# Adding gathered rows to a projection on TensorE instead of VectorE, in a graph network kernel

## The edit

Before the projection of a group, TensorE now multiplies the gathered rows of that group, all 8 x 64 columns at once, by the unit matrix into the PSUM bank of the projection, and the eight projections accumulate on it. ScalarE takes the relu from PSUM. VectorE no longer has a part in it, and the semaphore between VectorE and the other two is gone; TensorE waits for the gathers of a group before its product instead.

```diff
--- before.py
+++ after.py
@@ -378,7 +378,6 @@
         att_turned = sem("att_turned")
         att_ready = sem("att_ready")
         att_projected = sem("att_projected")
-        att_added = sem("att_added")
         att_relu = sem("att_relu")
         proj_in = sem("proj_in")
         turned = sem("turned")
@@ -787,15 +786,17 @@
                     last = nc.tensor.transpose(ps[0:F, ATT0 + j * P:ATT0 + (j + 1) * P], attr_ring[:, s, j, :], ident[:, :])
                 last.then_inc(att_turned, 1)
 
-            def project_attr(l, i, s, first=False):
+            def project_attr(l, i, s):
+
+                n = NPASS - 2 + l
+                m0 = MSG0 + BANK * (s % 2)
+                pe.wait_ge(gathered[s], i * (16 * GRP) + 16 * GRP * (ITERS * GATHERS.index(n) + 1))
+                nc.tensor.matmul(ps[:, m0:m0 + GRP * F], ident[:, :], msg_ring[:, s, 0:GRP * F], start=True, stop=False,
+                                 skip_group_check=True)
                 pe.wait_ge(att_ready, i * RING + (GPP * l + s + 1))
-                if not first:
-
-                    pe.wait_ge(att_added, i * RING + (GPP * l + s))
-                m0 = MSG0 + BANK * (s % 2)
                 for j in range(GRP):
                     last = nc.tensor.matmul(ps[:, m0 + j * F:m0 + (j + 1) * F], attrT[:, j * P:(j + 1) * P],
-                                            w_msge[l][:, :], start=True, stop=True, skip_group_check=True)
+                                            w_msge[l][:, :], start=False, stop=j == GRP - 1, skip_group_check=True)
                 last.then_inc(att_projected, 1)
 
             def run_pass(n):
@@ -805,7 +806,7 @@
                 if q.get("attr"):
                     l = n - (NPASS - 2)
                     turn_attr(l, 0, 0, first=(l == 0))
-                    project_attr(l, 0, 0, first=(l == 0))
+                    project_attr(l, 0, 0)
 
                     def steps(i, last=False):
                         for s in range(RING):
@@ -1085,8 +1086,9 @@
 
                 def steps(i, last=False):
                     for s in range(RING):
-                        act.wait_ge(att_added, i * RING + (GPP * l + s + 2))
-                        nc.scalar.activation(relu_ring[:, s, :], relu_ring[:, s, :], ACT.Relu).then_inc(att_relu, 1)
+                        act.wait_ge(att_projected, i * RING + (GPP * l + s + 1))
+                        m0 = MSG0 + BANK * (s % 2)
+                        nc.scalar.activation(relu_ring[:, s, :], ps[:, m0:m0 + GRP * F], ACT.Relu).then_inc(att_relu, 1)
                         if not (last and s == RING - 1):
                             ni, ns = (i, s + 1) if s + 1 < RING else (i + 1, 0)
                             attr_out(l, ni, ns)
@@ -1416,11 +1418,6 @@
                             if not (last and s >= RING - 2):
                                 ni, ns = (i, s + 2) if s + 2 < RING else (i + 1, s + 2 - RING)
                                 prepare(n, ni, ns)
-                            dve.wait_ge(gathered[s], i * (16 * GRP) + 16 * GRP * (ITERS * GATHERS.index(n) + 1))
-                            dve.wait_ge(att_projected, i * RING + (GPP * l + s + 1))
-                            m0 = MSG0 + BANK * (s % 2)
-                            v.tensor_tensor(relu_ring[:, s, :], ps[:, m0:m0 + GRP * F], msg_ring[:, s, 0:GRP * F],
-                                            ALU.add).then_inc(att_added, 1)
 
                     with dve.Fori(0, ITERS - 1) as i:
                         steps(i)
@@ -1527,8 +1524,6 @@
                 step(v.reciprocal(inv[k][:, :], inv[k][:, :]))
                 step(v.tensor_tensor(inv[k][:, :], inv[k][:, :], has[:, :], ALU.mult))
 
-
-            v.engine_nop().then_inc(att_added, 1)
 
             def saved(n):
                 dve.wait_ge(acc_saved, n)
```

## The computation

```python
def _mpnn_layer(h, efeat, src, dst, W_msg, b_msg, W_app, b_app, residual=True):
    h_src = h[src]
    m = jax.nn.relu(jnp.concatenate([h_src, efeat], axis=-1) @ W_msg + b_msg)
    agg = jax.ops.segment_sum(m, dst, num_segments=h.shape[0])
    h_new = jax.nn.relu(jnp.concatenate([h, agg], axis=-1) @ W_app + b_app)
    if residual:
        h_new = h_new + h
    return h_new
...
h1 = _mpnn_layer(feat, efeat, src, dst, W1_msg, b1_msg, W1_app, b1_app)
h2 = _mpnn_layer(h1, efeat, src, dst, W2_msg, b2_msg, W2_app, b2_app)
```

## Baseline

| | before |
|---|---|
| median time of 3 runs | 5420.53 us (5414.28 to 5422.73) |
| profiled execution: time, span | 5425.48 us, 5423.4 us |
| TensorE matmul busy in the span | 4111.9 us (76%) |
| VectorE busy | 1254.2 us (23%) |
| ScalarE busy | 862.6 us (16%) |
| GpSimd busy | 2591.9 us (48%) |
| chain that ended last | TensorE 42%, GpSimd 35%, issue 12%, ScalarE 5%, VectorE 3%, DMA 3% |

### One profiled run, no edit

The page is one execution under the profiler, slowest core; times in us unless marked ns, Lnnn a source line. Parts: engine busy times, 40 slices in busy tenths (PEclk is TensorE's granted clock), DMA queues, the critical chain, the costliest instruction groups (busy, mean ns, idle before and its releaser), DMA issues.

```text
span 5423.4 us, 81075 instructions
## 1 busy us (share of the span) xinstructions
PE 4111.9 (76%) x25054; PEld 3560.0 (66%) x25069; DVE 1254.2 (23%) x2599; ACT 862.6 (16%) x1322; POOL 2591.9 (48%) x2474
## 2 busy tenths in 40 slices
PE   5400397999999898676666667689998888878886
PEld 5300275898897698455543445579898777767776
DVE  7400396500000001333323223210001111111112
ACT  3200166000000000013341650000000111111111
POOL 1777787760000000377762777700000677737774
PEclk8555699998897699555555555589899555555555
DMA  3300046496584487123352541268686222222222
GB/s 125 64 2 2 29 159 203 160 309 220 191 278 136 175 285 239 68 59 96 102 127 94 168 140 22 23 198 283 222 286 225 56 50 50 48 35 51 50 50 31
DMA packets 495571, 693.07 MB, mean 128 GB/s; under 512 B 188287, under 2 KB 282898, under 8 KB 490866
## 3 DMA queue, kind: packets, MB, share of 16 engines
q1 hardware_dynamic: 415762, 595.27, 34.4%
q0 software_dynamic: 78560, 82.19, 7.5%
q10 hardware_dynamic: 1152, 14.48, 0.6%
HBM read 522.88 MB, written 168.80 MB: 128 GB/s over the span
## 4 chain that ended last, share of the span: by engine, by line
PE 42%; POOL 35%; issue 12%; ACT 5%; DVE 3%; DMA 3%; ACTq 1%; POOLq 0%; DVEq 0%; SPq 0%
POOL arena L600 28%; PE ps L734 26%; POOL records_p L561 7%; PE ps L696 5%; PE ps L864 3%; ACT arena L1044 2%; PE ps L855 1%; ACT ps L1047 1%; PE ps L773 1%; PE ps L868 1%; PE ps L922 1%; PE ps L895 1%; ACT arena L1071 1%; DMA table<-arena 1%; DVE arena L1170 1%
## 5 line engine op out<-in xcount | busy, mean ns | idle before, releaser
L600 POOL DMA_INDIRECT arena<-table,arena x1664 | 1739.1, 1045 | 1306.7 <-DMA table<-arena 798.1
L734 PEld LDWEIGHTS ps<-arena 128*128 128x128 f32 x12500 | 1409.5, 193 | 18.6 <-DMA arena<-adj 10.3
L734 PE MATMUL ps<-arena 128*128 x12500 | 1410.8, 276 | 13.7 <-DMA arena<-adj 13.7
L753 PE MATMUL ps<-arena 128*128 128x64 f32 x3328 | 790.7, 426 | 387.4 <-DMA arena<-table,arena 206.4
L753 PEld LDWEIGHTS ps<-arena 128*128 128x128 f32 x3328 | 733.6, 329 | 471.6 <-issue 459.4
L696 PE MATMUL ps<-arena 128*128 128x256 f32 x1456 | 342.4, 392 | 465.5 <-DVE arena L1360 417.3
L696 PEld LDWEIGHTS ps<-arena 128*128 128x128 f32 x1456 | 277.4, 194 | 531.5 <-issue 494.9
L589 POOL DMA_DIRECT2D table<-arena x2 | 1.2, 590 | 1112.1 <-DVEq L1472 1112.1
L582 POOL DMA_INDIRECT records_d<-arena,slot_d x391 | 463.5, 1185 | 121.2 <-issue 118.0
L561 POOL DMA_INDIRECT records_p<-arena,slot_p x391 | 379.4, 970 | 233.9 <-issue 123.1
L773 PE MATMUL ps<-arena 128*128 128x256 bf16 x728 | 285.3, 392 | 179.0 <-ACT ps L1047 96.7
(11 more groups left out here) (242 smaller groups left out, 2812.2 us busy)
## 6 DMA issues: line engine op xcount, KB each, us to landing
arena<-adj SPq DMA_DIRECT2D x750, 320.0 KB, 3.4
arena<-cnt_s SPq DMA_DIRECT2D x250, 320.0 KB, 3.4
arena<-cnt_d SPq DMA_DIRECT2D x250, 320.0 KB, 3.4
adj<-arena SPq DMA_DIRECT2D x25, 1600.0 KB
arena<-table,arena POOLq DMA_INDIRECT x1664
arena<-records_d SPq DMA_DIRECT2D x104, 256.0 KB, 3.0
cnt_d<-arena SPq DMA_DIRECT2D x50, 384.0 KB, 2.6
cnt_s<-arena SPq DMA_DIRECT2D x50, 384.0 KB, 3.7
```

The costliest lines, as they stand in the source:

```text
L600: nc.gpsimd.indirect_dma_start(out=msg_ring[:, s, j * F:(j + 1) * F], out_offset=None, in_=tables[n], in_offset=bass.IndirectOffsetOnAxis( ...
L734: last = nc.tensor.matmul(ps[:, c:c + P], adj_ring[:, j, k * P:(k + 1) * P], of[:, bass.ds(b, 1), :].rearrange("p a d -> p (a d)"), start= ...
L753: last = nc.tensor.matmul(ps[:, bass.ds(c, d)], sel_ring[:, s, j, :], rhs, start=False, stop=False, skip_group_check=True)
```

## Expected

The prediction took TensorE to become the bound in the two passes: 52 groups x 2 passes x 0.8 us, about +83 us, less some 8 us at the pass ends, +75 us, so 5496 us, range 5440 to 5535 us.

## Timing with the edit

The kernel needs nearly the same time, 0.4% more.

The changed kernel takes 5441.5 us (median of 7 runs, 5433.55 to 5448.45), the kernel before, measured beside it, 5420.57 us (median of 7): a ratio of 1.004, with a 95% interval of 1.0029 to 1.0052. It is 21 us slower. The profiled execution has a span of 5440.9 us, as against 5423.4.

A forecast was written before the change was run, and what follows sets the result against it.

The forecast's parts named there:

- 52 x 2 groups with 0.8 us more each: In the two edge-feature passes, each group was to take about 0.8 us longer, about +83 us in all.
- 8 us given back at the ends of the passes: The slow last gathers of each pass would be hidden, taking back some 8 us of the +83 us.
- GpSimd sets the pace before, at 10.4 us for eight gathers: In the two passes before the change, gathers of 1.30 us each were to bound a group of eight tiles.
- The unit product costs about 1.8 us: TensorE's new 512-column f32 product was counted as 1024 columns, as many as the eight transposes, about 1.8 us.
- TensorE's work becomes 11.0 us: TensorE's group work rises from 9.26 to about 11.0 us; register reads and overlap make the group about 11.25 us.
- So the bound moves to TensorE: In the two passes, TensorE's about 11.0 us a group would exceed the gathers' 10.43 us and set the pace.
- The other way: TensorE gets 2.4 GHz, its work falls to about 6 us, GpSimd paces, about 5419 us; within 0.2% given 0.10.

## Afterwards

### Why the prediction was wrong

The kernel became slower, as forecast, but by 21 us, and not by 75. The measured 5441.5 us lie at the lower edge of the range of 5440 to 5535, and the sum that led to 5496 failed in both of its terms: 52 x 2 groups with 0.8 us more each (+83 us; the gathers took 9 us more), and 8 us given back at the ends of the passes (they took 10 us more). That the sign came out right is in part luck: half of the loss came from where the prediction saw a gain.

The main cause of the 21 us has two halves of nearly the same size. With the change the two message passes take 563.8 and 563.7 us in place of 553.8 and 554.4, and this is all of the loss.

1. **Behind the last gather, 4.8 us a pass.** The unit product waits for the gathers, and the projection stands behind it. After the last landing there are 10.2 us to the close (product 2.0, projection 3.6, relu, sum), and were 5.3 (addition 0.7, relu, sum). With the projection put ahead of the unit product, and all else alike, it is 6.6 us.

2. **In the gathers, 4.8 us a pass.** GpSimd never waits for anyone in a pass: it goes from each gather to the next in 0.30 or 0.31 us, before and after. The 416 gathers took 540.5 us from the first start to the last, and take 545.2 with the change. A gather that starts while VectorE builds the 0/1 matrix is held until 0.81 to 0.83 us after that operation's end. Before, the building followed VectorE's addition, and so the landing of a group, and the gather it met took 1.40 us on the mean (49 of them a pass). The change took VectorE out of that chain; the building now starts at the end of TensorE's sum and meets a gather so that it takes 1.51 and 1.54 us (47 and 43 of them). With one more wait on VectorE that ties the building to the landing again, the gathers took 525.7 us and the kernel 36 us less than with the change, with TensorE's work untouched. With a matrix of an eighth of the size, which leaves seven of eight tiles with old ones, they took 519 us, and the kernel 47 us less.

The steps of the prediction, one by one:

- *GpSimd sets the pace before, at 10.4 us for eight gathers.* Right, but incomplete: 8 gathers of 1.25 us make 10.0, and the rest is the one gather that VectorE holds up. With a 0/1 matrix of an eighth of the size in the kernel before, the gathers of a pass fell from 540 to 518 us. The trace before shows the long gather beside the building (1.35 us, from 4501.78 us, while VectorE built from 4501.10 to 4502.32 us), and the prediction took a mean of 1.30 us over it.
- *The unit product costs about 1.8 us, as many columns as the transposes.* Nearly right: 1.95 us from start to start.
- *TensorE's work becomes 11.0 us, and 0.67 us for reading the registers come on top, less some overlap: 11.25 us.* This term was mis-sized. The sum starts right where the transposes end, so the read costs nothing here, and from start to start the transposes are 1.71 us and the sum 3.30, not 1.92 and 3.67. A group is 10.57 us, 0.14 us above the 10.43 before, where 0.8 us were forecast. The busy times of the rows contain the overlap with the next group of instructions, and must not be added up.
- *So the bound moves to TensorE.* This is the step that failed, together with the size above. GpSimd never waited for TensorE. The groups did come out at TensorE's time in most of the two passes: 40 and 32 of 51 took 10.53 to 10.62 us, from the first gather of one to the first gather of the next. But what holds GpSimd there is the building on VectorE, which TensorE's sum releases. Tied to the landing instead, with the same work on TensorE, the middle one of the groups took 10.03 us and the passes 544 and 545. TensorE can follow, because it does not stay at 1.2 GHz: the granted clock of the passes is 0.52 and 0.55 with the change, 0.55 and 0.56 in that run. With a 0/1 matrix of an eighth of the size, and gathers that took 519 us, it finished the pass in 538 us, where 52 groups of 10.57 us alone would be 550. With half of the unit product left out, and so 0.8 us less work a group, one pass still took 565 us, with 45 us of waiting for gathers.
- *The late last gathers of a pass are hidden and give back 8 us.* This term had the wrong sign: TensorE waited for the last gather as VectorE had, and had 5 us more to do after it, about +10 us for the kernel.
- *The other way: TensorE, without idle time, gets the full clock and the time does not move.* This was at work in part. With the change TensorE was busy for 180.00 of the 180 us from 4460 to 4640 us, and was granted 0.50 all the same; from 4640 to 4680 us it was granted 0.63, and caught up until it waited for a gather. So the full clock came now and then, and it took back some of TensorE's added work, but not the two halves above, which the prediction did not have.

The Trainium skill bears on the second half: "SBUF — State Buffer", section "Who interferes with whom", says that a VectorE operation with two tensors in SBUF as inputs contends with a GpSimd instruction that reads SBUF, and that the port pair they share is an exclusive lock. The traces here agree where the building is first: it has two such inputs, and the gather that starts after it ends 0.81 us behind it. Where the gather is first they show the lock only for its first moments: a building that started 0.18 us into a gather took its usual 1.23 us, and one that started together with a gather took 1.29.

What stays open is how firmly the building and the gathers keep step. In the changed kernel, at 1.2 GHz, GpSimd's group came out at TensorE's 10.57 us, as if the held gather took up just the difference: when GpSimd gains on TensorE, its gather starts earlier in the building and is held longer. With the building untied from the sum they no longer kept step, but no run changed TensorE's time in steps to see whether GpSimd's follows it; that two passes of one execution, with the same work, took 540 and 565 us with half of the unit product shows that the meeting can fall either way.

### What to carry to other kernels

When an operation is taken off an engine, ask what else that engine does and what had fixed the moment of it: here the operation left behind was the one that disturbed the gathers. The wait that the change removed had set its moment, and a wait for the landing, put on that operation itself, won 36 us. Put what does not need the late data ahead of what does, also inside one sum in PSUM: each pass ends with all that stands behind the last landing. With the unit product behind the projection the kernel took 45 us less than with the change, and 0.42% less than the kernel before (ratio 0.9958, 0.9943 to 0.9974). Take an engine's time per group from start to start, and do not call an engine the bound for being always busy at the low clock.

### What the runs showed of the hardware

- The order of TensorE's work goes with its granted clock. With the unit product ahead of the projection TensorE was busy for 541.8 of 563.8 us of a pass, with five waits of 11.4 us in all, and was granted 0.52. With the same work, but the unit product behind the projection and so right ahead of the transposes, it was busy for 461.8 of 546.9 us, waited for gathers 44 times for 77.7 us, and was granted 0.62 (the kernel before: 474.6 of 553.8 us, and 0.50). One group of that run shows where the clock rises: after 2.08 us of unit product and 1.91 us of transposes without idle time between, the sum takes 2.77 us in place of 3.51, and the projection 2.00 in place of 3.67; the next group, after a wait of 1.83 us, starts at 1.2 GHz again. Why this order is granted more was not tested.
- A gather issued by GpSimd ended 0.81 us after VectorE's operation in the kernel before (4503.13 and 4502.32 us), 0.83 with the change (4504.43 and 4503.60) and 0.81 with half of the unit product (5106.89 and 5106.08). It lost the time by which that operation reached beyond its start, less about 0.13 us. The other way round little is lost: with the change, a building that began at 4428.10 us, with a gather at 4428.14 us, took 1.29 us in place of 1.22, and that gather its usual 0.94.
